# Latent attention: the load of the next batch's rows issued in the second step of a batch instead of the fourth

## Chip, cores and metric

The kernel runs on one core of one Trainium2 chip. The metric is the device time of one execution in microseconds (us); lower is better. The kernel before takes 2714.18 us (median of three runs).

## What is computed

Two transformer layers, one after the other, on four sequences ("batches") of 1024 tokens with 256 channels, in float32. The first layer is a windowed attention, then a block of latent attention and a mixture of experts; the second is a rotary attention and another mixture of experts. The change lies in the latent attention of the first layer, of which this is the core (cut from the reference):

```python
# H, D = 16, 64;  R = 32;  ROPE = NOPE = 32;  x: (4, 1024, 256), normalized and modulated before
q = (x @ Wq).reshape(b, t, H, D).transpose(0, 2, 1, 3)
ckv = x @ Wkva
kv_latent, k_rope = (ckv[:, :, :R], ckv[:, :, R:])
kv = (kv_latent @ Wkvb).reshape(b, t, H, NOPE).transpose(0, 2, 1, 3)
q = jnp.concatenate([q_nope, _rope(q_rope)], axis=-1)
k = jnp.concatenate([kv, _rope(k_rope)], axis=-1)      # k_rope is shared by the heads
v = jnp.concatenate([kv, jnp.zeros_like(k_rope)], axis=-1)
att = jnp.einsum('bhqd,bhkd->bhqk', q, k) / jnp.sqrt(jnp.float32(D))
att = softmax(where(tril, att, -inf))
y = jnp.einsum('bhqk,bhkd->bhqd', att, v)
return y.transpose(0, 2, 1, 3).reshape(b, t, H * D) @ Wo
```

## The kernel before

The program is five phases: windowed attention, latent attention (`latent_attention`, line 957), experts, rotary attention, experts. Each engine has its own instruction stream, written out by hand in program order, and the engines meet only at semaphores. Every engine's stream in the latent attention walks over the same grid: 64 steps `m`, 16 for each of the four batches, and nine units `i` in a step. This text counts the steps of a batch from one, so the second step is `ls == 1` in the code (`ls = m % 16`), the fourth is `ls == 3`, the fifth `ls == 4`.

In a step, four heads (a group) of two tiles of 128 queries are worked on. **TensorE (PE)** computes in each unit a block of scores (lines 1611, 1613), looks ahead one or two steps for the scores from which row maxima are taken (line 1593), multiplies the exponentials of four units earlier with the values (line 1624), and in unit 1 projects the query of the step three ahead (line 1558). Every fourth step it also projects two tiles of finished output (line 1574), so the third, seventh, eleventh and fifteenth steps of a batch are longer. **ScalarE (ACT)** takes the exponentials (lines 1467, 1471). **VectorE (DVE)** reduces the row maxima (line 1233) and splits the exponentials into a high and a low part (line 1245); without the first, PE cannot reuse the bank of maxima (`reduced`), and without the second it has neither a free score bank nor an operand (`lowered`). **GpSimd (POOL)** applies the rotary embedding to the query of the step three ahead (lines 1358 to 1367) and the division by the row sums (line 1377). **SyncE (SP)** issues nearly all transfers, on one queue, in this order in each step: the store of the inverted row sums `l_rd` (line 1123), the swap of query rows `l_rps` for the rotary embedding (line 1072), the row sums `l_sd` (lines 1135, 1136), the broadcast `l_R` of the inverted sums (line 1142), the store of the rotated query `l_qd` (line 1080), the load of `l_sums` (line 1150), the load of the query into `l_QA` and `l_QB` (lines 1088, 1090). PE's first product with that query (line 1593) stands in the next step, in unit 3. SP waits on a semaphore before most of them, and what stands behind a wait waits with it.

While a batch is attended to, the next batch is prepared in between. SP's `load(b)` (line 1047) brings 1 MB of rows into `next_rows` (line 1051) and two rows of 256 numbers, broadcast to all partitions (lines 1052, 1053). It waits until the keys of the batch under way are made (`klo`) and, from the second time on, until the rows before have been used (`shifted`). In the fifth step DVE takes the statistics of these rows, `stats1` (line 1174), one tile of eight in each unit from unit 1 on; the first of them waits for the load:

```python
if t == 0:
    v.wait_ge(xload, 16 * b)
v.bn_stats(st[:, t, :], xb[:, t, :]).then_inc(stat1, 1)
```

Sixth step: mean, inverse root and normalization; sixth and seventh: scale and shift on POOL; eighth: second statistics `stats2` (line 1190), again eight tiles, of data that is in place. The last batch has no next one. In its stead the rows of the following phase are loaded in the third step of the fourth batch (`nxt.load`, line 1162, m = 50), and their eight statistics are taken in the fifth (`nxt.stats_of`, lines 1292 and 128, m = 52), with the same instruction in the same units. In the third step of each later batch SP also stores the finished rows of the batch before (line 1166), after waiting for that step's output projection.

Of the kernel before, what the change touches and what calls it, by code (L numbers as in the profile page):

```python
# [956 lines left out]
def latent_attention(nc, sems, X, Ud, ROWSd, ident, identb, causal, eps, W, K, nxt):  # L957
    L = LatentPlan()
    UNITS, LAG = L.UNITS, L.LAG
    with ExitStack() as ctx:  # L960
# [85 lines left out]
        def _(sp):  # L1046
            def load(b):
                sp.wait_ge(klo, 2 * b)
                if b >= 2:
                    sp.wait_ge(shifted, TT * (b - 1))  # L1050
                sp.dma_start(xb[:, :, :], X[:, b * TT:(b + 1) * TT, :]).then_inc(xload, 16)
                sp.dma_start(cb[:, :], ROWSd[2, b, :].partition_broadcast(P)).then_inc(cload, 16)
                sp.dma_start(sbias[:, :], ROWSd[3, b, :].partition_broadcast(P)).then_inc(cload, 16)

            def swap_keys(b, half):
                cols = slice(half * HALF, (half + 1) * HALF)
                sp.wait_ge(freed_a, L.after("piece", (b, L.CKV[half])))
                for odd in range(2):
                    sp.dma_start(ks[32 + odd:64:2, cols], kf[33 - odd:64:2, cols]).then_inc(kswap[half], 16)

            def double_keys(b, half):
                cols = slice(half * HALF, (half + 1) * HALF)
                sp.wait_ge(khi, 2 * b + half + 1)
                sp.dma_start(KK[64:128, b % 2, cols].bitcast(F32), KK[0:64, b % 2, cols].bitcast(F32))\
                    .then_inc(kdup, 16)

            def swap_query(d):
                sp.wait_ge(qact, 2 * d + 1)
                if d >= 2:
                    sp.wait_ge(roped, d - 1)  # L1070
                for odd in range(2):
                    sp.dma_start(rps[odd:P:2, d % 2], rp[1 - odd:P:2, d % 2]).then_inc(qswap[d % 2], 16)

            def store_query(d):
                sp.wait_ge(roped, d + 1)
                sp.wait_ge(freed_v, L.after("query", d))
                if d >= 2:
                    sp.wait_ge(qready[(d - 2) % 4], 32 * ((d - 2) // 4 + 1))
                for h in range(4):
                    sp.dma_start(QD[d % 2, :, :, h, :].rearrange("c i x -> i c x"),  # L1080
                                 qs[32 * h:32 * h + 32, d % 2].bitcast(F32).rearrange("i a c x -> i (a c) x"))\
                        .then_inc(qstored[d % 2], 16)

            def load_query(d):
                sp.wait_ge(qstored[d % 2], 64 * (d // 2 + 1))
                if d >= 4:
                    sp.wait_ge(scored, UNITS * (d - 3))
                sp.dma_start(QA[:, d % 4].rearrange("p h t q -> p (h t q)").bitcast(F32),
                             QD[d % 2].rearrange("c i h x -> (c i) (h x)")).then_inc(qready[d % 4], 16)
                sp.dma_start(QB[0:64, d % 4].rearrange("p h t q -> p (h t q)").bitcast(F32),  # L1090
                             QD[d % 2, 0:2].rearrange("c i h x -> (c i) (h x)"))\
                    .then_inc(qready[d % 4], 16)
# [22 lines left out]
            for m in range(L.FIRST, L.LAST + 1):  # L1115
                d, c, r = m + 3, m - 1, m - 2
                b, ls = m // 16 + 1, m % 16
                ahead = L.is_step(m) and b < B
                if L.is_step(r):
                    sp.wait_ge(inverse, r + 1)  # L1120
                    if r >= 2:
                        sp.wait_ge(rready[r % 2], 32 * (r // 2))
                    sp.dma_start(RD[r % 2].rearrange("o (a e) -> (o a) e", e=8), rsum[:, r % 2, :])\
                        .then_inc(rstored[r % 2], 16)
                if ahead and ls in (12, 13):
                    swap_keys(b, ls - 12)
                if ahead and ls == 13:
                    double_keys(b, 0)
                if L.asks(d):
                    swap_query(d)  # L1130
                if L.is_step(c):
                    sp.wait_ge(evacuated, 2 * c + 2)
                    if c >= 2:
                        sp.wait_ge(sready[c % 2], 16 * (c // 2))
                    sp.dma_start(SD[c % 2, 0:1], Osb[64:65, c % 3, :, 0:2 * P]).then_inc(sstored[c % 2], 16)
                    sp.dma_start(SD[c % 2, 1:2], Osb[0:1, c % 3, :, 2 * P:]).then_inc(sstored[c % 2], 16)
                if L.is_step(r):
                    sp.wait_ge(rstored[r % 2], 16 * (r // 2 + 1))
                    if r >= 2:
                        sp.wait_ge(normal, 2 * (r - 1))  # L1140
                    for odd in range(2):
                        sp.dma_start(R[64 * odd:64 * odd + 64, r % 2].rearrange("p t q -> p (t q)"),
                                     RD[r % 2, odd].partition_broadcast(64)).then_inc(rready[r % 2], 16)
                if L.asks(d):
                    store_query(d)
                if L.is_step(c):
                    sp.wait_ge(sstored[c % 2], 32 * (c // 2 + 1))
                    if c >= 2:
                        sp.wait_ge(inverse, c - 1)
                    sp.dma_start(sums[:, c % 2, :], SD[c % 2].rearrange("o t (a e) -> (o t a) e", e=8))\  # L1150
                        .then_inc(sready[c % 2], 16)
                if L.asks(d):
                    load_query(d)
                if ahead and ls == 3:
                    load(b)
                if ahead and ls == 13:
                    double_keys(b, 1)
                if m == 16 * (B - 1) + 2:
                    sp.wait_ge(ustore, 32)
                    sp.wait_ge(klo, 2 * B)  # L1160
                    sp.wait_ge(shifted, TT * (B - 1))
                    nxt.load(sp, Ud[:, 0:TT, :])
                if m % 16 == 2 and m > 16:
                    b = m // 16 - 1
                    sp.wait_ge(freed_v, L.after("out", (4 * b + 3, 1)))
                    sp.dma_start(Ud[:, b * TT:(b + 1) * TT, :], ub[:, b % 2]).then_inc(ustore, 16)
# [1804 lines left out]
```

## Time and profile before

| what | us |
|---|---|
| median of three runs (2714.02 to 2718.8) | 2714.18 |
| the profiled execution | 2710.34 |
| its span, first to last instruction | 2708.6 |
| PE busy in the span | 2462.0 |
| DVE busy in the span | 1797.3 |

The profile is of one execution. Its views give the busy time of each engine, for each engine what ended its idle time (the waits), instructions in order of time (the timeline), sums over chosen stretches of time (windows) with the granted TensorE clock (1.00 is 2.4 GHz), and for each DMA the time from issue to landing. A number in brackets behind an instruction is the idle time of its engine just ahead of it and what ended that.

### The profile page before, as it was taken

The page shows a single profiled execution, that of the slowest core. Times are in us where ns is not written, and L with a number is a line of the kernel's source. Part 1 is how long each engine was busy: PE and PEld are TensorE (multiplying, and loading weights), DVE is VectorE, ACT ScalarE, POOL GpSimd, SP SyncE. Part 2 cuts the span into 40 slices and gives each one's busy share as a digit, 9 for nine tenths or more (in the row PEclk, how much of TensorE's full clock was granted, in tenths as well). Part 3 has the DMA queues.
Part 4 walks back from the last instruction along what each step waited for, and adds up shares of the span by engine and source line. Part 5 has one row for each costly group of instructions (what it writes and reads, how often), then busy time and mean ns, then how long its engine had stood idle before and what let it go on. Part 6 is the DMA issues. An engine that isn't in the chain of part 4 may idle for free. (4 is left out here: it accounts for less than half of the span.)

```text
span 2708.6 us, 44572 instructions
## 1 busy us (share of the span) xinstructions
PE 2462.0 (91%) x16668; PEld 1996.9 (74%) x16732; DVE 1797.3 (66%) x3098; ACT 1313.1 (48%) x1967; POOL 841.0 (31%) x982
## 2 busy tenths in 40 slices
PE   7999869899999999999999879999778878999998
PEld 5777656677777777777777658888667766888887
DVE  6888855876768676876677545566466657666564
ACT  5666534666655665666666523333244443332322
POOL 1233423444335443534333211221346641010000
PEclk8999988999999999999999979999889998999999
DMA  4101124433333334333433140110200121000000
GB/s 137 29 31 51 32 64 113 122 101 95 105 126 103 102 96 133 96 103 99 141 93 111 44 162 9 49 49 9 106 12 34 34 76 63 9 34 26 8 9 16
DMA packets 126727, 191.90 MB, mean 71 GB/s; under 512 B 34329, under 2 KB 89905, under 8 KB 122865
## 3 DMA queue, kind: packets, MB, share of 16 engines
q1 hardware_dynamic: 124720, 188.52, 22.3%
q8 instruction: 134, 2.20, 0.3%
q10 hardware_dynamic: 1792, 0.53, 0.1%
q14 instruction: 81, 0.66, 0.1%
HBM read 119.49 MB, written 55.34 MB: 65 GB/s over the span
## 5 line engine op out<-in xcount | busy, mean ns | idle before, releaser
L1233 DVE TENSOR_REDUCE l_negmax<-l_mx 128x1 f32<-128x512 f32 (+3 forms) x608 | 394.0, 654 | 133.0 <-PE l_mx L1593 132.1
L1467 ACT ACTIVATE l_Phi<-l_s 128x1024 fp32r<-128x1024 f32 x288 | 295.2, 1025 | 263.0 <-PE l_s L1613 255.0
L1245 DVE TENSOR_TENSOR l_Plo<-l_s,l_Phi 128x1024 fp32r<-128x1024 f32 x288 | 350.1, 1215 | 13.5 <-ACT l_s L1471 12.7
L2687 ACT ACTIVATE m_hidhi<-m_h 128x512 fp32r<-128x512 f32 x168 | 106.4, 633 | 458.8 <-DVE m_h L2538 458.8
L1624 PE MATMUL l_o<-l_Phi,l_V 128*128 128x256 f32 x1152 | 307.8, 289 | 7.0 <-ACT l_Osb L1479 2.4
L1611 PE MATMUL l_s<-l_QA,l_KK 128*128 128x512 f32 x576 | 282.9, 491 | 27.9 <-DVE l_Plo L1245 23.0
L1624 PE MATMUL l_o<-l_Plo,l_V 128*128 128x256 f32 x1152 | 300.6, 283 | 0.0
L1471 ACT ACTIVATE l_s<-l_s 128x1024 f32<-128x1024 f32 x288 | 294.9, 1024 | 0.0
L1593 PE MATMUL l_mx<-l_KK,l_QA 128*128 128x512 f32 (+3 forms) x768 | 272.4, 394 | 12.3 <-DVE l_negmax L1233 8.7
L1624 PEld LDWEIGHTS l_o<-l_Phi,l_V 128*128 128x128 f32 x1152 | 220.3, 191 | 42.4 <-issue 31.1
L1613 PE MATMUL l_s<-l_QB,l_KL 65*128 65x512 f32 x576 | 230.3, 400 | 0.0
L1624 PEld LDWEIGHTS l_o<-l_Plo,l_V 128*128 128x128 f32 x1152 | 219.7, 191 | 13.1
L2792 PE MATMUL m_a<-m_wdhi,m_hidhi 128*128 128x256 f32 x672 | 214.9, 320 | 6.5 <-DVE m_tmp L2523 4.6
L1377 POOL TENSOR_TENSOR l_Y<-l_Osb,l_R 64x512 f32<-64x512 f32 x128 | 163.9, 1281 | 164.6 <-DMA l_R<-l_rd 155.6
L1358 POOL TENSOR_TENSOR l_rp<-l_rp,l_cos 128x256 f32<-128x256 f32 x64 | 47.0, 734 | 492.3 <-DMA l_rps<-l_rp 490.8
L2542 DVE TENSOR_TENSOR m_hidlo<-m_h,m_hidhi 128x512 fp32r<-128x512 f32 x168 | 120.9, 719 | 107.7 <-ACT m_hidhi L2687 107.7
L2530 DVE TENSOR_TENSOR m_sg<-m_sg,m_c 128x512 f32<-128x512 f32 x128 | 87.8, 686 | 155.3 <-remote 80.9
L2792 PE MATMUL m_a<-m_wdhi,m_hidlo 128*128 128x256 f32 x672 | 190.3, 283 | 0.0
L2792 PE MATMUL m_a<-m_wdlo,m_hidhi 128*128 128x256 f32 x672 | 189.8, 282 | 0.0
L1593 PEld LDWEIGHTS l_mx<-l_KK,l_QA 128*128 128x128 f32 x768 | 142.1, 199 | 30.4 <-issue 14.4
L1611 PEld LDWEIGHTS l_s<-l_QA,l_KK 128*128 128x128 f32 x576 | 110.7, 192 | 61.6 <-DVE l_Plo L1245 42.3
L2693 ACT ACTIVATE m_sg<-m_g 128x512 f32<-128x512 f32 x168 | 99.7, 593 | 81.1 <-PE m_g L2769 81.0
(458 smaller groups left out, 6166.4 us busy)
## 6 DMA issues: line engine op xcount, KB each, us to landing
l_qd<-l_qs SPq DMA_DIRECT2D x256, 128.0 KB, 2.4
l_QA<-l_qd SPq DMA_DIRECT2D x64, 512.0 KB, 3.7
l_QB<-l_qd SPq DMA_DIRECT2D x64, 256.0 KB, 4.3
l_R<-l_rd SPq DMA_DIRECT2D x128, 128.0 KB, 2.9
xs<-next_store SPq DMA_DIRECT2D x32, 256.0 KB, 2.0
l_rps<-l_rp SPq DMA_DIRECT2D x128, 64.0 KB, 1.9
next_rows<-xs SPq DMA_DIRECT2D x6, 1024.0 KB, 6.3
next_store<-in_x SPq DMA_DIRECT2D x4, 1024.0 KB, 10.7
```

What stands on the lines that cost most here:

```text
L1233: v.tensor_reduce(negmax[:, n % 2, at + h0:at + h1], piece_of(number, chunk), AX.X, ALU.max, negate=True).then_inc(reduced, 1)
L1245: v.tensor_tensor(Plo[:, s % 3].rearrange("p u h q -> p (u h q)"), S2[s % 2][:, :], Phi[:, s % 3].rearrange("p u h q -> p (u h q)").bitcas ...
L1377: g.tensor_tensor(Y[rows, quad % 2, 2 * grp:2 * grp + 2].rearrange("p j t q -> p t j q"), Osb[rows, r % 3, :, odd * 2 * P:(odd + 1) * 2 * ...
L1467: a.activation(Phi[:, s % 3].rearrange("p u h q -> p (u h q)"), S2[s % 2][:, :], ACT.Exp, scale=L_D ** -0.5).then_inc(exped, 1)
L1471: a.activation(S2[s % 2][:, :], S2[s % 2][:, :], ACT.Exp, scale=L_D ** -0.5).then_inc(exped, 1)
L1593: mm = pe.matmul(bank[:, h - h0, :], QA[:, n % 4, h, t, :], KK[:, b % 2, k0 * P:k1 * P], start=not diagonal, stop=(h == h1 - 1), skip_grou ...
L1611: pe.matmul(bank, KK[:, b % 2, k * P:(k + 1) * P], QA[:, m % 4, :, t, :], start=not diagonal, stop=False, skip_group_check=diagonal)
L1613: pe.matmul(bank, KL[:, b % 2, k * P:(k + 1) * P], QB[:, m % 4, :, t, :], start=False, stop=True, skip_group_check=diagonal).then_inc(scor ...
L1624: mm = pe.matmul(O[:, odd * 2 * P:(odd + 1) * 2 * P].rearrange("p (j q) -> p j q", j=2), V[:, b % 2, k, 64 - 64 * odd:192 - 64 * odd], src ...
L2542: v.tensor_tensor(hidlo[:, n % 3, :], h[:, n % 2, :], hidhi[:, n % 3, :].bitcast(F32), ALU.subtract).then_inc(low, 1)
L2687: a.activation(hidhi[:, n % 3, :], h[:, n % 2, :], ACT.Copy).then_inc(high, 1)
L2792: mm = pe.matmul(acc[q // 2][:, (q % 2) * C:(q % 2 + 1) * C], x[:, n % 3, q * P:(q + 1) * P], w[:, j, :], start=(j == 0 and q % 2 == 0 and ...
```

## The change

One condition in SP's stream: the call of `load(b)` moves from the end of the fourth step of a batch to the end of the second, two steps earlier. It applies to three loads (batches 2, 3 and 4, issued during batches 1, 2 and 3). Nothing else differs; the streams of PE, DVE, ACT and POOL are the same.

```diff
                 if L.asks(d):
                     load_query(d)
-                if ahead and ls == 3:
+                if ahead and ls == 1:
                     load(b)
                 if ahead and ls == 13:
                     double_keys(b, 1)
```

SP's stream before, at the end of the fourth step of the first batch (`next_rows`, `next_scale`, `next_bias` are the load; the rows behind it are the fifth step):

```order
L1088 DMA l_QA<-l_qd 128x1024
L1090 DMA l_QB<-l_qd 64x1024
L1051 DMA next_rows<-xs 128x2048
L1052 DMA next_scale<-rows 128x256
L1053 DMA next_bias<-rows 128x256
L1123 DMA l_rd<-l_rsum 128x8
L1072 DMA l_rps<-l_rp 64x256 x2
```

The three transfers stand between the query load of the fourth step and the first transfers of the fifth.

SP's stream in the changed kernel, second step to end of third, in the second batch (in the first batch the rows are the same up to the load of `l_QB` of the third step, without the store of `u`):

```order
L1090 DMA l_QB<-l_qd 64x1024
L1051 DMA next_rows<-xs 128x2048
L1052 DMA next_scale<-rows 128x256
L1053 DMA next_bias<-rows 128x256
L1123 DMA l_rd<-l_rsum 128x8
L1072 DMA l_rps<-l_rp 64x256 x2
L1135 DMA l_sd<-l_Osb 2x1x256
L1136 DMA l_sd<-l_Osb 2x1x256
L1142 DMA l_R<-l_rd 64x512 x2
L1080 DMA l_qd<-l_qs 32x4x256 x4
L1150 DMA l_sums<-l_sd 128x8
L1088 DMA l_QA<-l_qd 128x1024
```

The load now stands ahead of all transfers of the third step, and, in the second and third batch, ahead of the store of the finished rows (`u`, line 1166) that closes the third step; before, it stood two steps' transfers and that store later.

## Rows read from the trace of the kernel before

**Rows 1.** The page's head and its part 1: span, busy time of each engine.

```profile
span 2708.6 us, 44572 instructions
...
PE 2462.0 (91%) x16668; PEld 1996.9 (74%) x16732; DVE 1797.3 (66%) x3098; ACT 1313.1 (48%) x1967; POOL 841.0 (31%) x982
```

**Rows 2.** Waits of DVE: who waited for whom; us in total, times, longest.

```profile
DVE next_st L1177 <- DMA next_rows<-xs: 14.4, 3, 5.1
```

**Rows 3.** Timeline of SP, end of the first batch's fourth step: start, duration, instruction.

```profile
497.80 0.58 SPq L1051 DMA_DIRECT2D next_rows<-xs  x1
...
499.42 0.39 SPq L1123 DMA_DIRECT2D l_rd<-l_rsum  x1
```

**Rows 4.** DMA issues from 497.7 to 499.5: KB each, us to landing.

```profile
next_rows<-xs SPq DMA_DIRECT2D x1, 1024.0 KB, 7.8
...
l_rd<-l_rsum SPq DMA_DIRECT2D x1, 4.0 KB, 7.1
```

**Rows 5.** Timeline of DVE, start of the first batch's fifth step.

```profile
505.58 0.43 DVE L1177 BATCH_NORM_STATS2 next_st<-next_rows 128x6 f32<-128x256 f32 x1 [4.79 <-DMA next_rows<-xs]
```

**Rows 6.** Timeline of PE in the first batch's fifth step.

```profile
507.07 0.47 PE L1593 MATMUL l_mx<-l_KK,l_QA 128*128 128x512 f32 x1 [2.67 <-DVE l_negmax L1233]
...
508.71 0.50 PE L1611 MATMUL l_s<-l_QA,l_KK 128*128 128x512 f32 x1 [0.69 <-DVE l_Plo L1245]
```

**Rows 7.** Windows between query projections (L1558): length, busy (count) of PE, PEld, DVE, ACT, POOL, PEclk, DMA.

```profile
469.49:484.64 15.15, 14.54 (x84) 11.32 (x83) 11.03 (x18) 10.94 (x15) 5.87 (x7) 1.00 0.38 105
500.38:520.24 19.86, 16.22 (x85) 12.46 (x84) 14.36 (x34) 11.22 (x15) 5.86 (x7) 0.91 0.48 152
557.91:572.74 14.83, 14.60 (x85) 11.00 (x83) 13.96 (x26) 10.04 (x14) 5.87 (x7) 1.00 0.34 102
716.61:732.10 15.49, 14.87 (x84) 11.36 (x83) 11.52 (x18) 10.93 (x15) 5.86 (x7) 1.00 0.40 122
747.75:769.07 21.32, 21.12 (x117) 17.30 (x116) 11.78 (x20) 10.94 (x15) 5.86 (x7) 1.00 0.43 148
784.46:805.54 21.08, 17.21 (x85) 13.49 (x84) 14.23 (x34) 11.24 (x15) 5.84 (x7) 0.84 0.50 147
1002.91:1018.31 15.40, 14.83 (x84) 11.36 (x83) 11.96 (x18) 10.94 (x15) 5.86 (x7) 1.00 0.51 155
1070.51:1090.09 19.58, 16.24 (x86) 12.51 (x85) 14.21 (x34) 11.24 (x15) 5.84 (x7) 0.91 0.52 158
1317.48:1338.81 21.33, 21.13 (x117) 17.28 (x116) 11.77 (x20) 10.93 (x15) 5.86 (x7) 1.00 0.48 151
1354.41:1370.85 16.44, 14.48 (x86) 11.37 (x85) 14.45 (x34) 11.03 (x15) 5.86 (x7) 1.00 0.36 108
```

**Rows 8.** Timeline of POOL: first rotary product of the third and the fifth step, first batch.

```profile
474.40 0.73 POOL L1358 TENSOR_TENSOR l_rp<-l_rp,l_cos 128x256 f32<-128x256 f32 x1 [11.37 <-DMA l_rps<-l_rp]
...
506.94 0.73 POOL L1358 TENSOR_TENSOR l_rp<-l_rp,l_cos 128x256 f32<-128x256 f32 x1 [9.29 <-DMA l_rps<-l_rp]
```

**Rows 9.** Timeline of SP, end of the first batch's second and third step.

```profile
467.49 0.50 SPq L1090 DMA_DIRECT2D l_QB<-l_qd  x1
...
478.02 2.97 SPq L1080 DMA_DIRECT2D l_qd<-l_qs  x4
481.04 0.45 SPq L1150 DMA_DIRECT2D l_sums<-l_sd  x1
...
483.20 0.46 SPq L1090 DMA_DIRECT2D l_QB<-l_qd  x1
```

**Rows 10.** DMA issues at the end of that third step.

```profile
l_QB<-l_qd SPq DMA_DIRECT2D x1, 256.0 KB, 4.4
```

**Rows 11.** Timeline of PE: first product with that query, unit 3 of the fourth step.

```profile
488.50 0.40 PE L1593 MATMUL l_mx<-l_KK,l_QA 128*128 128x512 f32 x1
```

**Rows 12.** Timeline of DVE: inversions of row sums, first batch's fourth step and third batch's first.

```profile
483.15 0.19 DVE L1253 RECIPROCAL l_rsum<-l_sums 128x8 f32<-128x8 f32 x1
...
1001.81 0.20 DVE L1253 RECIPROCAL l_rsum<-l_sums 128x8 f32<-128x8 f32 x1 [1.26 <-DMA l_sums<-l_sd]
```

## The prediction

> **What bounds the kernel now.** I read the page's head first: PE is busy 91% of the span, DVE 66% [rows 1]. So a transfer matters only where PE in the end waits for it. Next I read the waits of DVE and looked for the moved load: the first statistic of a batch's rows (L1177) waited for it three times, 14.4 us in all [rows 2], 4.79 us of it in the first batch [rows 5]. SP's timeline tells why: the load is issued at 497.80, only at the end of the fourth step [rows 3], and lands 7.8 us later [rows 4], at 505.6; DVE wanted it at about 500.8 (505.58 less 4.79). Whether PE feels that is in PE's own timeline of the same stretch: it stands 2.67 us for a row maximum and then 0.69 us for a low part, both DVE's [rows 6]. DVE's queue runs in order, so everything behind the waiting statistic is late.
>
> The price of it I take from the length of the step, because idle gaps leave out the clock. The windows run from one query projection on PE to the next, once per step, so a window's length is the step's length on PE [rows 7]. In the first batch the fifth step (window 500.38:520.24) takes 19.86 us, in the second (784.46:805.54) 21.08, in the third (1070.51:1090.09) 19.58. Their granted clock is 0.91, 0.84 and 0.91, that is, part of each ran at 1.2 GHz after the stall; the other seven windows there have 1.00.
>
> **What the change does, part by part.**
>
> *The wait that goes.* The load is issued two steps earlier. In the first batch it would follow the issue that ends at 467.99 [rows 9] and DVE's need comes at about 500.8: 32.8 us against 7.8 us of landing. The stall at L1177 goes to zero in all three batches. What is a fifth step worth without it? The trace holds a twin. In the fourth batch (window 1354.41:1370.85) the same step has the same work: the same number of DVE instructions (34) in 14.45 us against 14.36 us in the first batch, eight statistics among them, but its rows were loaded in that batch's third step. It takes 16.44 us at clock 1.00 [rows 7]. I take that length. The savings are 19.86 - 16.44 = 3.42, 21.08 - 16.44 = 4.64 and 19.58 - 16.44 = 3.14, together 11.20 us. The other end is the eighth step (557.91:572.74), which also has eight statistics of data in place: 14.83 us. By it the sum is 5.03 + 6.25 + 4.75 = 16.03 us. I prefer the twin, because it has the same place in the batch, behind a fourth step that leaves DVE just as far behind PE; the eighth step follows a long one in which DVE caught up.
>
> *The three issues on SP.* They take 1.62 us of SP's time (497.80 to 499.42) [rows 3], and stand ahead of other transfers then. Moved off the fifth step, they free that place; I count nothing for that, as the twin has no load there and contains it. In the new place they delay the store of inverted sums by 1.62 us. That store, issued right behind the load in the trace, took 7.1 us [rows 4]; SP comes to need it (L1142) only after the next swap and the sums. The load's own two waits, on the keys and on the use of the previous rows, were met in the batch before, so SP stands for nothing new.
>
> *What the load does to the third step.* The query chain of that step is what follows it on the queue: swap, rotary product, store, load, first product on PE. In the trace the load holds up the swap of the step behind it: POOL's first rotary product in that step starts at 506.94, 6.56 us after the projection at 500.38, where in the third step it starts at 474.40, 4.91 us after 469.49 [rows 7, 8]. Counted from the step this is 1.65 us of delay. Counted from the load, POOL starts 1.34 us after the landing (506.94 less 505.6). In its new place the load follows the issue at 467.49 that ends at 467.99 [rows 9], would land 7.8 us later at 475.8, and POOL would start at 477.1: 2.74 us late. The two counts differ because the load would lie 1.1 us later against its step. I take 2.74, since the rows are about the swap waiting for the load.
>
> The Trainium skill, DMA: Bandwidth & Descriptors, section Queues, rings and completion order, has a rule that speaks against the change: all transfers that SP issues share one ring per DMA engine, and an engine takes up descriptors in ring order. By it a small transfer behind the load waits the load out, which is the count of 2.74; the count of 1.65 would make the sum 1.1 us better. The trace agrees with the rule in that POOL started only after the load had landed.
>
> In the first batch the query of the third step is loaded at 483.20 and lands 4.4 us later, at 487.60 [rows 9, 10]; PE needs it at 488.50 [rows 11]. The slack is 0.90, so PE waits 2.74 - 0.90 = 1.84 us, once. In the second batch the third step is longer (21.32 against 15.15 us [rows 7]) because of the output projections; the slack there is 0.90 + 6.17 = 7.07 us, likewise in the third batch, so nothing is lost. That a 1 MB load inside a third step costs PE nothing in itself, the fourth batch shows: 21.33 us with one, 21.32 us in the second batch without [rows 7].
>
> The row sums (L1150, at 481.04 [rows 9]) stand behind the store on SP and are late by the same 2.74 us at most. DVE inverts them at 483.15 [rows 12] and could wait that long. The nearest case: 1.26 us of such a wait in the third batch's first step [rows 12], and that step took 15.40 us against 15.49 in the second batch, whose window follows no such wait that I found [rows 7]. So I add nothing; PE's two losses would overlap anyway. The bounds for the first batch's third and fourth steps are 0 and 2.74 us.
>
> *The sum.* 11.20 - 1.84 = 9.36 us. The profiled execution took 2710.34 us, its span 2708.6; it would be 2701.0. It lies 3.84 us below the median of the runs, 2714.18; on that median the change gives 2704.8 us.
>
> **The rivals.** What a measurement of this kernel tells from no change is about 0.2%, 5.4 us here.
>
> *A larger gain.* The fifth steps come down to the eighth's 14.83 us. For it: the same eight statistics. Against it: the twin. 16.03 us less give 2698.2.
>
> *The loss in the third step comes in all three batches.* The late sums hold DVE for the full 2.74 us each time, whatever the step's length, and PE feels all of it: 11.20 - 8.22 = 2.98 us of gain, 2711.2. For it: the transfers are the same in each batch. Against it: 6.17 us more room in two of three.
>
> *No change, because DVE's idle time was covered.* DVE is busy only 66%, and an idle engine that is not the bottleneck may cost nothing: 2714.2. Against it: PE's 2.67 and 0.69 us, and the clock [rows 6, 7]. The same result would come if the load, despite its early place, were held by one of its semaphores until the fourth step; both are met a batch before, so I give that next to nothing.
>
> The Trainium skill, Perfetto Trace Analysis, section Identifying the Most-Contended Engine, says to improve first the engine with the highest occupancy; read strictly, DVE's stall would be worth nothing here. The rows on PE disagree: a stall on the less busy engine reached it.
>
> *Slower.* The load holds the query chain of the third step much longer than in the rows, by x us in each batch, and PE stands at its first product with that query (L1593, fourth step, unit 3). The price is (x - 0.90) + 2 (x - 7.07). It passes the 11.20 us saved from x = 8.75 on, and is slower by over 5.4 us from x = 10.6; at x = 12 the kernel takes 2723.9. For it: small transfers behind the load were seen to land late, 7.1 us for 4 KB [rows 4]. Against it: no more than the load's 7.8 us can be held back at one point, and the swap is issued when half of that is over.
>
> **How the numbers follow.** The forecast, the twin's length less a loss of 0 to 2.74 us in the first batch (2703.0 to 2705.7): 0.70. Larger gain: 0.13. Loss in all three batches: 0.10. No change: 0.04. Slower: 0.03. The forecast and the larger gain are faster by over 0.2%; 0.01 of the loss in three batches also, where it stays under 5.8 us: 0.84. Within 0.2%: 0.13. Slower: 0.03. The range goes from the larger gain, 2698.0, to the loss in all three batches, 2711.2.
>
> **What would show it.** In the changed kernel's profile DVE's wait at L1177 is gone from the waits; the three windows of the fifth step are near 16.4 us at clock 1.00; L1051 stands near 468 us on SP; PE's 2.67 us ahead of L1593 in the fifth step is gone. In the first batch's third step POOL's first rotary product starts some 7.6 us after the projection, and PE waits one to two us for the query's landing in the fourth step, in the first batch alone. If the fifth steps remain near 20 us, the stall was not what made them long. If the third or fourth steps of the second and third batch grow by more than a microsecond, the loss I put into one batch is in all. A gain of under 5.4 us or one over 16 makes the forecast wrong.

## The result and the profile after

| | kernel before | changed kernel |
|---|---|---|
| median, 20 runs each on one chip (us) | 2717.53 (2713.37 to 2721.64) | 2706.62 (2699.08 to 2713.88) |
| the profiled execution (us) | 2710.34 | 2706.07 |

The ratio is 0.9957, with a 95% interval of 0.9949 to 0.9965: 0.43% faster; the medians lie 10.9 us apart (their quotient is 0.9960). The forecast was 9.36 us less, a ratio of 0.9966. The two profiled executions differ by 4.3 us only; what goes into that, the last section tells.

The page's head after answers to [rows 1]: PE's busy time is 5.4 us less, part of which had been spent at the low clock.

```profile
span 2704.3 us, 44572 instructions
...
PE 2456.6 (91%) x16668; PEld 1993.2 (74%) x16732; DVE 1799.9 (67%) x3098; ACT 1310.8 (48%) x1967; POOL 839.6 (31%) x982
```

The wait of [rows 2] is gone. The view of line L1177 lists what the engine idled for ahead of its 24 instructions (durations are ns: least, median, most), and nothing stands there:

```profile
L1177 DVE BATCH_NORM_STATS2 next_st<-next_rows x24: 410/411/417, 499.3 to 1083.4; 128x6 f32<-128x256 f32 x24
its engine sat idle before it (us, times) until:
who waited for it (us, times):
```

Windows of the changed kernel, cut as in [rows 7]: third to sixth step of the first batch, third, fifth and sixth of the second, fifth of the third.

```profile
468.04:483.19 15.15, 14.54 (x84) 11.31 (x83) 10.22 (x16) 10.93 (x15) 5.84 (x7) 1.00 0.61 176
483.19:499.01 15.82, 14.90 (x86) 11.22 (x84) 12.91 (x21) 10.14 (x15) 5.85 (x7) 1.00 0.48 154
499.01:515.45 16.44, 14.48 (x86) 11.37 (x84) 14.44 (x34) 11.02 (x15) 5.83 (x7) 1.00 0.36 111
515.45:531.89 16.44, 14.62 (x86) 11.20 (x84) 14.79 (x24) 10.04 (x14) 10.71 (x14) 1.00 0.35 106
745.58:766.88 21.30, 21.09 (x116) 17.27 (x115) 11.77 (x20) 10.92 (x15) 5.82 (x7) 1.00 0.59 191
782.37:798.82 16.45, 14.52 (x85) 11.37 (x84) 14.45 (x34) 11.02 (x15) 5.84 (x7) 1.00 0.35 107
798.82:815.29 16.47, 14.53 (x85) 11.15 (x84) 14.80 (x24) 10.03 (x14) 10.71 (x14) 1.00 0.33 101
1068.53:1084.99 16.46, 14.55 (x86) 11.38 (x85) 14.45 (x34) 11.02 (x15) 5.84 (x7) 1.00 0.37 108
```

The fifth steps take 16.44, 16.45 and 16.46 us at clock 1.00, where they took 19.86, 21.08 and 19.58 at 0.91, 0.84 and 0.91: 3.42 + 4.63 + 3.12 = 11.17 us less. Their length is the twin's to 0.02 us, DVE's 34 instructions included. The third step of the first batch is as long as before (15.15), and the fourth takes 15.82 where the windows of [rows 7] put it between 484.64 and 500.38, 15.74: 0.08 us more. That is one execution of each. In two others of the same instructions (the second profile of the changed kernel, and the first batch of the run with a short division, which differs from the changed kernel only in later batches) the fourth step takes 15.42 and 16.37 us, in the second profile of the kernel before 15.45: its price lies between nothing and some 0.9 us.

What the load does in its new place is told by four timelines of that stretch: SP, POOL, DVE and PE.

```profile
466.59 0.58 SPq L1051 DMA_DIRECT2D next_rows<-xs  x1
...
479.29 1.78 SPq L1080 DMA_DIRECT2D l_qd<-l_qs  x4
481.12 0.46 SPq L1150 DMA_DIRECT2D l_sums<-l_sd  x1
...
483.39 0.46 SPq L1090 DMA_DIRECT2D l_QB<-l_qd  x1
```

```profile
475.69 0.73 POOL L1358 TENSOR_TENSOR l_rp<-l_rp,l_cos 128x256 f32<-128x256 f32 x1 [14.13 <-DMA l_rps<-l_rp]
```

```profile
483.18 0.20 DVE L1253 RECIPROCAL l_rsum<-l_sums 128x8 f32<-128x8 f32 x1 [1.40 <-DMA l_sums<-l_sd]
```

```profile
487.66 0.50 PE L1593 MATMUL l_mx<-l_KK,l_QA 128*128 128x512 f32 x1 [0.44 <-DMA l_QB<-l_qd]
```

Read against the projection at 468.04: POOL's first rotary product starts 7.65 us behind it (4.91 before, [rows 7, 8]), so the query chain is 2.74 us late; the stores of the rotated query start 11.25 us behind it (8.53 before, [rows 7, 9]), still 2.72 late; but the load of `l_QB` stands at 15.35 (13.71 before), only 1.64 late: from the start of the four stores to that load it is 4.10 us here and was 5.18. PE waited 0.44 us for it, and DVE 1.40 us for the late row sums.

### The profile page after: what moved, and what is told of

It reads as the page before. It is cut to its first block and busy times, and to the rows that moved or that the text cites. A ratio compares the mean times of both kernels' runs of the same rounds, so it can differ in the third digit from the quotient of the medians.

```text
span 2704.3 us, 44572 instructions
## 1 busy us (share of the span) xinstructions
PE 2456.6 (91%) x16668; PEld 1993.2 (74%) x16732; DVE 1799.9 (67%) x3098; ACT 1310.8 (48%) x1967; POOL 839.6 (31%) x982
## 5 line engine op out<-in xcount | busy, mean ns | idle before, releaser
L1245 DVE TENSOR_TENSOR l_Plo<-l_s,l_Phi 128x1024 fp32r<-128x1024 f32 x288 | 349.9, 1215 | 13.1 <-ACT l_s L1471 12.7
L1593 PE MATMUL l_mx<-l_KK,l_QA 128*128 128x512 f32 (+3 forms) x768 | 271.5, 393 | 5.3 <-DMA l_KK<-l_KK 2.8
L1593 PEld LDWEIGHTS l_mx<-l_KK,l_QA 128*128 128x128 f32 x768 | 141.7, 198 | 23.0 <-issue 6.2
L2769 PE MATMUL m_u<-m_hThi,m_wuhi 128*128 128x512 f32 x336 | 134.0, 399 | 6.1 <-DVE m_h L2538 6.1
```

What stands on the lines that cost most here:

```text
L1245: v.tensor_tensor(Plo[:, s % 3].rearrange("p u h q -> p (u h q)"), S2[s % 2][:, :], Phi[:, s % 3].rearrange("p u h q -> p (u h q)").bitcas ...
L1593: mm = pe.matmul(bank[:, h - h0, :], QA[:, n % 4, h, t, :], KK[:, b % 2, k0 * P:k1 * P], start=not diagonal, stop=(h == h1 - 1), skip_grou ...
L2769: mm = pe.matmul(bank[n % 2][:, :], w[:, j, k, :], x[:, b % 2, k, cols], start=(m == 0), stop=(m == len(parts) - 1))
```

## Experiments

The theory is the prediction's: the gain is the stall of DVE at L1177, less what the load holds up behind it. Its rivals: the gain comes from the three issues and the traffic that left the fifth step, or the load costs something in all three batches. The first run moves the load half as far, the second takes the stall away and leaves the load where it was, the third doubles the load. The others try what is left in the fifth step, look at the sixth, and repeat both kernels. Ratios are to the kernel before, run beside them on the same chip: 2715.61 us (22 runs) for the first four, 2715.52 us (16 runs) for the last four.

### The load one step earlier only

```diff
-                if ahead and ls == 1:
+                if ahead and ls == 2:
                     load(b)
```

> The load stands in the third step, between the old and the new place. Theory of the wait (the gain is DVE's wait at its first statistic, gone wherever the load is early enough): the wait is gone, the three fifth steps take 16.4 us, and the time is 9 to 12 us under the kernel before, within 2 us of the changed kernel. Rival, the place (the gain comes from clearing the crowd of transfers at the place the load left, and the new place has its own price): the third and fourth steps differ from the changed kernel's by over a microsecond each, and so does the time by 3 us or more.

Measured: 2706.41 us (2702.18 to 2709.86, 8 runs), ratio 0.996 [0.9946, 0.9975]. The time came as expected, the three fifth steps of 16.4 us did not. Those of the second and third batch are the twin's again (16.44 each); that of the first is not:

```profile
499.03:519.09 20.06, 16.58 (x85) 12.46 (x84) 15.92 (x37) 11.03 (x15) 5.86 (x7) 0.91 0.43 119
788.01:804.45 16.44, 14.47 (x85) 11.37 (x84) 14.45 (x34) 11.03 (x15) 5.85 (x7) 1.00 0.38 111
```

DVE does not wait for the rows there. Its timeline and PE's show another wait of the same size, and SP's timeline where it comes from:

```profile
483.29 0.58 SPq L1051 DMA_DIRECT2D next_rows<-xs  x1
...
496.25 1.78 SPq L1080 DMA_DIRECT2D l_qd<-l_qs  x4
498.13 0.40 SPq L1150 DMA_DIRECT2D l_sums<-l_sd  x1
```

```profile
501.92 0.20 DVE L1253 RECIPROCAL l_rsum<-l_sums 128x8 f32<-128x8 f32 x1 [5.38 <-DMA l_sums<-l_sd]
```

```profile
503.73 0.77 PE L1611 MATMUL l_s<-l_QA,l_KK 128*128 128x512 f32 x1 [2.82 <-DVE l_Plo L1245]
```

The row sums stand on SP behind the query's chain, which stands behind the load. Against the changed kernel's third step, they are issued 13.92 us behind the projection (484.21) and not 13.08; they land in 3.8 us and not 2.0; and DVE wants them 12.33 us behind it and not 13.74. That is 0.84 + 1.8 + 1.41 us, on top of the 1.40 us there: 5.45, and DVE stood 5.38. The windows of two microseconds show what PE's clock did after it had stood: 1.2 GHz, then part of the next window.

```profile
502.00:504.00 2.00, 0.27 (x1) 0.27 (x2) 2.00 (x4) 0.00 (x0) 0.00 (x0) 0.95 0.64 190
504.00:506.00 2.00, 2.00 (x8) 1.39 (x8) 1.17 (x4) 0.00 (x0) 0.00 (x0) 0.50 0.93 270
506.00:508.00 2.00, 2.00 (x12) 1.87 (x11) 2.00 (x3) 0.29 (x1) 0.95 (x2) 0.70 0.00 0
```

So the danger that the prediction saw behind the load is real, and one step decides. With the load at the end of the third step the first batch's fifth step is 20.06 - 16.44 = 3.62 us longer than in the changed kernel; its fourth step, no longer behind the load, is 1.00 us shorter (14.82). From the third step to the fifth the first batch takes 50.02 us, against 47.41 in the changed kernel and 50.75 in the kernel before: most of what it had gained is lost. The second and third batch lose nothing.

### The wait without the move

The load stays in the fourth step; the eight statistics are taken in units 5 to 8, two at a time, so that the rows have landed.

```diff
-                    if ls == 4 and i >= 1:
-                        stats1(b, i - 1)
+                    if ls == 4 and i >= 5:
+                        stats1(b, 2 * i - 10)
+                        stats1(b, 2 * i - 9)
```

> The load stays in the fourth step, as before; the eight statistics are taken two at a time in the last four units of the fifth step, in place of one in each unit from the second on, so that they ask for the rows some 6.5 us later. Theory of the wait: DVE waits under 0.5 us at L1177, the fifth steps take 16 to 17 us, and the time is 8 to 12 us under the kernel before, though no transfer has moved. Rival, the place: the load still crowds the fifth step's transfers, whose steps stay at 18.5 us or more, and the gain is under 4 us.

Measured: 2705.57 us (2699.09 to 2713.52, 9 runs), ratio 0.9966 [0.9949, 0.9982]. Windows of the first two fifth steps (the third takes 16.31 us):

```profile
501.57:517.89 16.32, 14.74 (x85) 11.29 (x84) 13.62 (x32) 11.02 (x15) 5.85 (x7) 1.00 0.53 147
782.67:798.99 16.32, 14.74 (x85) 11.29 (x84) 13.62 (x32) 11.02 (x15) 5.87 (x7) 1.00 0.55 158
```

With the load where it was, its issues and its traffic in the fifth step (DMA share 0.53 here, 0.36 in the changed kernel), the steps are as short as with the load moved. DVE does not wait at L1177. The stall of DVE accounts for the whole length of the steps; SP's three issues and the transfer beside PE cost nothing that shows.

### Twice the load

A second megabyte is loaded behind the first, into a buffer that is not in use then, with a semaphore of its own.

```diff
                 sp.dma_start(xb[:, :, :], X[:, b * TT:(b + 1) * TT, :]).then_inc(xload, 16)
+                sp.dma_start(nxt.store[:, 0], X[:, b * TT:(b + 1) * TT, :]).then_inc(xload2, 16)
```

> The changed kernel with a second load of 1 MB, to a place that nothing reads, issued right behind the first in the second step: the suspected cost doubled. By the slack worked out in the prediction (0.90 us in the first batch, 7.07 in the others) the query chain of the third step is late by some 9 to 10.5 us, the price 11 to 16 us, and the kernel as slow as before or up to 5 us slower. Rival, more slack than the rows gave: PE waits under 4 us in the first batch and nothing in the others, and the kernel stays 6 us or more under the kernel before.

Measured: 2708.86 us (2701.63 to 2716.7, 12 runs), ratio 0.9971 [0.9956, 0.9986]. Third and fourth step of the first batch, and the third of the second batch:

```profile
472.40:488.48 16.08, 14.63 (x85) 11.27 (x84) 10.32 (x15) 10.86 (x15) 5.15 (x7) 1.00 0.63 209
488.48:507.08 18.60, 16.53 (x85) 12.57 (x84) 12.95 (x21) 10.36 (x15) 6.54 (x8) 0.91 0.51 149
753.83:775.14 21.31, 21.11 (x116) 17.29 (x115) 11.77 (x20) 10.93 (x15) 5.82 (x7) 1.00 0.67 217
```

The first batch loses 0.93 + 2.78 = 3.71 us against the changed kernel's 15.15 and 15.82, the others at most 0.24 (a fourth step of 15.73 against 15.49). DVE waits long for the row sums again, but that is not what PE stands for in the fourth step: it stands for the query's load (lines are shifted by three in this kernel, so L1596 is L1593 of the others):

```profile
490.35 0.20 DVE L1256 RECIPROCAL l_rsum<-l_sums 128x8 f32<-128x8 f32 x1 [3.78 <-DMA l_sums<-l_sd]
```

```profile
494.90 0.80 PE L1596 MATMUL l_mx<-l_KK,l_QA 128*128 128x512 f32 x1 [1.53 <-DMA l_QB<-l_qd]
```

Behind DVE's 3.78 us PE waits only 0.22 us for a row maximum. The rest of the 2.78 us goes with the clock, 0.91 in this step. In the third step PE stands 0.86 us for ACT's small load into `l_QB` (from `l_md`).

The expectation failed, and its rival came true. The query chain is late by 5.58 us and not by 9 to 10.5 (POOL's first product starts 10.49 us behind the projection, 4.91 before), and the kernel stays 6.75 us under the kernel before. The price of a longer load is paid where a short third step follows. The rival "loss in all three batches" falls even for two megabytes.

### The statistics in the third step

With the load at the end of the first step and the statistics in the third, the fifth step has no statistics at all.

```diff
-                if ahead and ls == 1:
+                if ahead and ls == 0:
                     load(b)
...
-                    if ls == 4 and i >= 1:
+                    if ls == 2 and i >= 1:
                         stats1(b, i - 1)
```

> The changed kernel with the load one step earlier still (first step of a batch) and the eight statistics in the third step in place of the fifth; in the second and third batch DVE is busy only some 11.8 of the third step's 21.3 us. Theory of the wait, carried on (what is left of the fifth step's length above 15 us is DVE's eight statistics): the fifth steps fall from 16.45 to 15.0 to 15.4 us, the third steps of the second and third batch stay at 21.3, that of the first batch grows by 1 to 1.5 us; 2 to 4 us under the changed kernel. Rival (DVE's work costs PE the same wherever it stands): the third steps grow by what the fifth lose, and the time is the changed kernel's within 1 us.

Measured: 2702.79 us (2699.42 to 2706.11, 6 runs), ratio 0.9952 [0.9936, 0.9967]. Third and fifth step of the first batch:

```profile
471.86:487.87 16.01, 15.13 (x85) 11.13 (x84) 15.31 (x28) 11.05 (x15) 5.85 (x7) 1.00 0.41 119
503.37:519.27 15.90, 14.73 (x85) 11.29 (x84) 11.90 (x26) 11.03 (x15) 6.08 (x8) 1.00 0.38 109
```

Without the statistics the fifth steps take 15.90, 15.88 and 15.87 us, some 0.56 less each and not the microsecond or more that I had expected. In the first batch's short third step they cost 0.86 (0.47 when the kernel was run again); in the long ones, where PE is busy 21.12 of 21.32 us in the second batch, nothing. By the steps this is worth about 1 us. The same kernel was run again with the last group:

> Load in the first step, statistics in the third, once more, beside the changed kernel on the same chip. By the steps of the profiles (fifth steps 15.9 against 16.45 us three times, third step of the first batch 0.9 us longer) it is 1 us faster than the changed kernel, no more; by the first medians 3.8 us faster. If the steps tell all, the two medians lie within 2 us.

Measured: 2703.66 us (2701.24 to 2708.59, 5 runs), ratio 0.9964 [0.9951, 0.9977]. The fifth step of the first batch takes 15.87 us again. Beside the changed kernel on the same chip (2707.84 us, below) the median is 4.18 us lower, more than the 2 us that were expected if the steps tell all. The ratios, 0.9964 against 0.9968, lie only some 1 us apart, and so do 0.9952 and the changed kernel's first 0.9957; their intervals overlap. That it is faster than the changed kernel is not settled. The clock of the ninth and tenth steps may be a part of the difference (last section).

### The sixth steps

In the changed kernel's profile the sixth steps of the first two batches took 16.44 and 16.47 us, where the profile of before has 15.50 (520.24 to 535.74) and 15.70. PE, DVE and POOL there, first batch:

```profile
529.10 0.47 PE L1611 MATMUL l_s<-l_QA,l_KK 128*128 128x512 f32 x1 [1.57 <-DVE l_Plo L1245]
```

```profile
525.66 1.70 DVE L1187 TENSOR_SCALAR next_rows<-next_rows,next_mv,next_rstd 128x256 f32<-128x256 f32 x2
```

```profile
525.91 2.63 POOL L1377 TENSOR_TENSOR l_Y<-l_Osb,l_R 64x512 f32<-64x512 f32 x2 [1.95 <-DMA l_R<-l_rd]
```

A pair of normalizations takes 1.70 us on DVE while POOL divides. To see whether POOL's division is what stretches it, it was cut to 8 of 128 columns in the two sixth steps of the second and third batch (so most of the normalized output of these heads is not computed).

```diff
+                    n = 8 if r in (19, 35) else P
...
-                        R[rows, r % 2].rearrange("p t (j q) -> p t j q", j=2), ALU.mult).then_inc(normal, 1)
+                        R[rows, r % 2].rearrange("p t (j q) -> p t j q", j=2)[:, :, :, 0:n], ALU.mult)\
+                        .then_inc(normal, 1)
```

> The changed kernel; POOL's division of the fourth group (L1377), which falls into the sixth step, is cut to 8 of 128 columns in the second and third batch, so that part of the output is not computed there. Theory of the collision (the sixth step of the second batch grew from 15.70 to 16.47 us because POOL's division, now running at the time of DVE's second pair of normalizations, holds DVE: 1.72 us a pair in place of 0.73): the sixth steps of the second and third batch take 15.2 to 15.7 us. Rival (the longer sixth step is DVE's lag from a fifth step without a pause): 16.4 us in the second batch as in the changed kernel.

Measured: 2702.14 us, one execution. DVE, POOL and the window of the sixth step, second batch:

```profile
812.08 0.73 DVE L1187 TENSOR_SCALAR next_rows<-next_rows,next_mv,next_rstd 128x256 f32<-128x256 f32 x2
```

```profile
812.26 0.66 POOL L1378 TENSOR_TENSOR l_Y<-l_Osb,l_R 64x32 f32<-64x32 f32 x2 [1.89 <-DMA l_R<-l_rd]
```

```profile
801.85:817.34 15.49, 14.52 (x86) 11.16 (x85) 13.81 (x25) 10.04 (x14) 9.74 (x15) 1.00 0.28 87
```

Beside the short division the pair takes 0.73 us and the step 15.49 (third batch 15.47). So the division stretches the pair. But a stretched pair alone costs nothing: in the first batch of the kernel before the division meets the third pair, and the step takes 15.50 us.

```profile
532.70 1.74 DVE L1187 TENSOR_SCALAR next_rows<-next_rows,next_mv,next_rstd 128x256 f32<-128x256 f32 x2
```

The first batch of this run, where the division is whole, shows the same: third pair stretched, step 15.56. What costs is the second pair, since the split (L1245) that PE waits for stands behind it.

The Trainium skill, SBUF — State Buffer, section SBUF: two separate sides, says that GpSimd and certain instructions of DVE (those in a 2-port performance mode, or with two inputs in SBUF) share one pair of ports, which the one that starts first holds for its whole instruction while the other blocks. The trace agrees in the duration, 0.73 us against 1.70 for the same pair; that L1187 is an instruction of that kind, no run here shows.

But is it the change that brings them together? Both kernels were profiled again.

> The changed kernel once more, for a second profile and a direct comparison with the kernel before and with the early statistics. What the change does recurs: fifth steps 16.4 us, no wait at L1177, fourth step of the first batch within 0.5 us of 15.8. What was the clock of one execution does not: the ninth, tenth and thirteenth steps of the batches come at 1.00 or at 0.85 to 0.97 in other places than in the first profile. Rival (the change itself lowers the clock there): the ninth and tenth steps of the first and second batch are again below 1.00.

> The kernel before once more, for a second profile. Theory: the fifth steps again take 19.5 to 21.1 us with 4.5 to 5.1 us of DVE's wait each; the ninth, tenth and thirteenth steps show the lower clock in one to three places, as in the changed kernel. Rival: the kernel before keeps a clock of 1.00 in its ninth and tenth steps in this execution too, so that the dips there belong to the change.

Measured: the changed kernel 2707.84 us (2701.24 to 2712.98, 11 runs), ratio 0.9968 [0.9957, 0.9979], fifth steps 16.43, 16.43, 16.42, sixth 16.55, 16.49, 15.70. The kernel before 2717.47 us, one execution, with 15.3 us of DVE's wait at L1177 in three. Its fifth step, first batch:

```profile
503.07:523.32 20.25, 16.23 (x86) 12.46 (x85) 14.30 (x34) 11.27 (x15) 5.84 (x7) 0.92 0.48 152
```

The kernel before has the long sixth step too (16.50, 16.45 and 16.45 in the three batches). Which pair the division meets depends on when `l_R` lands in that execution. In the twelve sixth steps of these four profiles the seven long ones (16.44 to 16.55 us) are those whose division starts 10.39 to 10.57 us behind the projection; in the other five it starts at 10.66 or later, and they take 15.5 to 15.8. The kernel before has three long ones of six, the changed kernel four of six, so nothing here makes them an effect of the change.

What was expected of the changed kernel recurs: no wait at L1177, and 15.42 us in the fourth step of the first batch. On the clock neither side came out whole. In the changed kernel the ninth and tenth steps of the first batch are below 1.00 again, those of the second are not; the kernel before keeps 1.00 there in the first and second batch and falls below it in the third. The last section comes back to that.

## Why the prediction was right, and which term was off

**The stall.** Right, and to 0.03 us: it goes in all three batches, and the twin gave the length that is left, 11.20 us predicted and 11.17 found; the second profiles of both kernels give 60.49 - 49.28 = 11.21. The second experiment shows that it was the wait, since without it the steps are as short with the load left in its place. The eighth step's 14.83 us was the wrong model: even with no statistics at all a fifth step takes 15.87 us, so its length is not DVE's eight statistics alone.

**The issues on SP.** Priced at nothing; right, by the second experiment, which kept them in the fifth step.

**The delay behind the load.** 2.74 us was predicted for POOL's first product and 2.74 found (7.65 less 4.91). That the hundredths agree is luck: in the second profile it is 2.21, in the first batch of the run with a short division 2.91. The count from the landing holds: POOL starts 1.30 us after it (475.69 less 466.59 and 7.8 of landing), 1.34 before. Issues at that place:

```profile
next_rows<-xs SPq DMA_DIRECT2D x1, 1024.0 KB, 7.8
...
l_rd<-l_rsum SPq DMA_DIRECT2D x1, 4.0 KB, 7.0
```

That is the rule of ring order from the Trainium skill, DMA: Bandwidth & Descriptors, section Queues, rings and completion order, and the trace agrees with it once more: 4 KB behind the load took 7.0 us; the same store a step later, with no such load ahead of it, took 3.9.

**PE's wait in the fourth step.** This is the term that was mis-sized: "so PE waits 2.74 - 0.90 = 1.84 us, once". The place was right, PE's first product with the query, in the first batch. Found: 0.44 us of wait and 0.08 us of step. In the second profile PE does not wait there, in the first batch of the run with a short division it waits 0.89 us. The working carried the whole delay through to the query's load. It did not arrive there whole: the stores start 2.72 us late, the load only 1.64. From the start of the four stores to the load of `l_QB` the kernel before took 5.18 us [rows 9], the changed kernel 4.10. The second profiles repeat it, first the kernel before, then the changed one:

```profile
480.99 1.81 SPq L1080 DMA_DIRECT2D l_qd<-l_qs  x4
...
486.21 0.46 SPq L1090 DMA_DIRECT2D l_QB<-l_qd  x1
```

```profile
482.69 1.78 SPq L1080 DMA_DIRECT2D l_qd<-l_qs  x4
...
486.79 0.46 SPq L1090 DMA_DIRECT2D l_QB<-l_qd  x1
```

That is 5.22 and 4.10 us. SP issues the load once the stores have landed, so it is their landing that comes sooner when they start late, by some 1.1 us. The 2.97 us that SP took for the four stores in [rows 9] are not the reason: in the second profile they take 1.81, and the load stands no earlier. Why the landing takes longer in the kernel before, no run here shows. Of the 0.44 us, most came back in the same step: a later wait of PE for `l_QB` (from `l_md`) is 0.22 us long, and was 0.82.

Without the 1.84 us the sum would have been 11.20 us, a ratio of 0.9959, inside the measured interval; with it the sum lies just outside. The second measurement, 0.9968 [0.9957, 0.9979], holds both. So it is the traces that show the term too large, and not the time of the whole.

**The late row sums.** Priced at nothing for the step: right in the changed kernel, where DVE waited 1.40 us in one profile and 0.89 in the other, and the fourth step took 15.82 and 15.42 us. The reason given, that a step behind a wait of 1.26 us was no longer than others, covers waits of that size only. In the first experiment DVE stood 5.38 us for the sums and PE 2.82 us for DVE: there the loss comes at the sums (L1253), and not at the query (L1593) where I had looked for it. In the third it comes at the query, though DVE stood 3.78 us for the sums. Which of the two chains binds differs between these runs.

**A reading that proves less.** That a load of 1 MB inside a third step costs PE nothing was read from the fourth batch, 21.33 us against 21.32. There the load is issued at 1331.74, 14.26 us into the step and behind its query load, and lands only in the next step; it says nothing of a load ahead of the query chain. That the long third steps do bear one is shown by the changed kernel: 21.30 us in the second batch.

**The rivals.** The larger gain fell with the eighth step as model. The loss in all three batches fell: third steps of 21.3 us hide it, with two megabytes too. No change fell: PE did stand for DVE, and without the stall the fifth steps run at a clock of 1.00. By the Trainium skill, Perfetto Trace Analysis, section Identifying the Most-Contended Engine, the engine with the highest occupancy is to be improved first. By busy time that is PE here, and it was on PE that the stall of DVE, busy 66%, cost its 11.17 us; what failed is the strict reading, that such a stall is worth nothing. The slower case fell too, but its mechanism exists: with two megabytes ahead of the query chain PE stands 1.53 us at L1593 in the first batch, and with the load one step later the first batch loses 2.61 us, by the row sums.

## What to carry to other kernels

Look for another place in the same trace where the step runs without the stall, and take that length, clock included: it gave the sum of the three steps to 0.03 us. A transfer on a shared queue is best issued ahead of the step with the most slack behind it; find out which chain behind it has the least, and follow every link of it, the small loads too. A delay need not pass down a chain whole: of 2.72 us at the stores 1.64 reached the load behind them. That a delay is handed on whole is an assumption, to be checked link by link.

## What was not expected of the hardware

The same instructions take different times from one execution to the next, in either kernel, as the granted clock falls or not. The thirteenth steps of the second and third batch in the second profile of the kernel before (that of the first takes 20.24 us at 1.00):

```profile
933.53:954.97 21.44, 21.17 (x121) 16.57 (x119) 11.60 (x19) 12.60 (x18) 10.89 (x11) 0.92 0.27 84
1220.76:1243.77 23.01, 22.78 (x120) 17.82 (x119) 11.75 (x19) 12.60 (x18) 10.87 (x11) 0.85 0.25 79
```

PE is busy all but some 0.2 to 0.3 us of each, and yet the clock fell in both; in the last the windows of 2 us show 0.50, that is 1.2 GHz, from 1236 to 1242, after more than 30 us in which PE had stood for less than half a microsecond. In the first two profiles the thirteenth, ninth and tenth steps differ by 5.4 us in the changed kernel's disfavour (one thirteenth step 23.02 against 21.43; ninth and tenth 35.48, 34.92 and 33.17 against 33.49, 33.11 and 33.11). That is most of the way from the 10.9 us between the medians to the 4.3 us between the two profiles: a single execution of each would have shown less than half of the gain.

In one place the difference goes with the kernel. The ninth step of the first batch, in the two profiles of the changed kernel:

```profile
568.69:587.96 19.27, 16.29 (x90) 12.51 (x88) 17.08 (x38) 11.74 (x16) 7.75 (x9) 0.95 0.34 104
572.30:591.11 18.81, 16.27 (x89) 12.51 (x88) 16.60 (x38) 11.75 (x16) 7.75 (x9) 0.95 0.34 109
```

And in the two of the kernel before:

```profile
572.74:590.77 18.03, 15.38 (x89) 11.87 (x88) 16.37 (x37) 11.75 (x16) 7.76 (x9) 1.00 0.37 108
576.59:594.33 17.74, 15.40 (x90) 11.85 (x88) 16.07 (x37) 11.75 (x16) 7.75 (x9) 1.00 0.35 112
```

With the tenth step it is 35.48 and 34.94 us against 33.49 and 33.20. The other runs divide the same way: with the load ahead of the fifth step and the statistics in it (load one step earlier, twice the load, short division) 35.0 to 35.3 us, the clock below 1.00; with late or early statistics 33.2 to 33.7 us at 1.00. That is five executions against five. In the second and third batch there is no such order, the pattern was found afterwards among many steps, and why the clock should fall there is open. If it belongs to the change, it takes back some 1.8 us of the 11.2; that it does is not shown.
